# The first attention of an eight-core decoder kernel rewritten: scores from 32-row slices in float32, and the exponential's correction summed by TensorE

**Trace summary.** How to read it: one execution, slowest core, us unless ns; L and a number is a source line. 1 busy time by engine, 2 the same in 40 slices (tenths; PEclk the granted TensorE clock), 3 DMA queues, 4 the chain that set the end, 5 groups by cost and what they waited for, 6 DMA issues and landing times.

```text
span 261.8 us, 3616 instructions; the slowest of 8 cores (253.2 to 261.8 us)
## 1 busy us (share of the span) xinstructions
PE 214.9 (82%) x1278; PEld 161.9 (62%) x1287; DVE 177.6 (68%) x368; ACT 108.7 (42%) x212; POOL 136.1 (52%) x113
## 2 busy tenths in 40 slices
PE   4396889876997877878999974978996998888875
PEld 1144578775763333677999943647962786666654
DVE  0429678888426656286777787278845658999993
ACT  2305156552020543624343370528431636676641
POOL 9206952888870000799999999930000005565520
PEclk9659599998569999999999998899999999999999
DMA  6985330000046000033345533540000001778600
GB/s 137 248 254 201 120 123 1 0 3 0 1 138 234 33 0 0 3 120 121 123 149 172 162 120 120 161 184 18 3 3 0 0 3 38 218 234 247 225 4 21
DMA packets 10589, 25.78 MB, mean 98 GB/s; under 512 B 1593, under 2 KB 2763, under 8 KB 10443
## 3 DMA queue, kind: packets, MB, share of 16 engines
q1 hardware_dynamic: 9867, 23.35, 28.6%
q10 hardware_dynamic: 704, 2.20, 2.8%
HBM read 25.42 MB, written 0.13 MB: 98 GB/s over the span
## 4 chain that ended last, share of the span: by engine, by line
PE 46%; DVE 26%; ACT 9%; issue 9%; DMA 5%; POOL 4%; SPq 0%; ACTq 0%; DVEq 0%
PE PS L227 7%; PE PS L331 6%; PE PS L230 6%; PE PS L228 6%; PE PS L670 5%; DMA WA<-in_w 5%; PE PS L458 4%; DVE m_hidden L1600 4%; ACT W_high L197 3%; DVE QKN L875 3%; POOL PR L766 2%; POOL TT L758 2%; DVE PR L898 2%; DVE PR L896 2%; PE PS L619 1%
## 5 line engine op out<-in xcount | busy, mean ns | idle before, releaser
L205 POOL TENSOR_TENSOR W_low<-W,W_high 128x768 fp32r<-128x768 f32 x43 | 79.7, 1854 | 60.5 <-ACT W_high L197 57.9
L331 PE MATMUL PS<-filler 128*128 128x512 bf16 x140 | 43.7, 432 | 17.4 <-DVE mv L365 5.6
L331 PEld LDWEIGHTS PS<-filler 128*128 128x128 bf16 x149 | 14.4, 110 | 35.6 <-DVE mv L365 8.8
L195 POOL TENSOR_SCALAR W_high<-W 128x768 fp32r<-128x768 f32 x32 | 27.3, 852 | 12.2 <-DMA W<-in_moe_w 12.2
L670 PE MATMUL PS<-V,PR 128*128 128x64 f32 x160 | 23.2, 300 | 2.4 <-POOL PR L766 2.4
L670 PEld LDWEIGHTS PS<-V,PR 128*128 128x128 f32 x160 | 22.4, 218 | 4.0 <-POOL PR L766 3.6
L227 PE MATMUL PS<-m_YT_high,W_high 128*128 128x256 f32 x72 | 19.3, 291 | 2.4 <-DVE PS L1326 2.4
L227 PE MATMUL PS<-W_high,m_YT_high 128*128 128x512 f32 x36 | 15.2, 421 | 4.8 <-issue 3.8
L228 PE MATMUL PS<-m_YT_high,W_low 128*128 128x256 f32 x72 | 18.4, 279 | 0.0
L205 DVE TENSOR_TENSOR W_low<-W,W_high 128x768 fp32r<-128x768 f32 x11 | 17.2, 1563 | 1.5 <-ACT W_high L197 1.0
L197 ACT ACTIVATE W_high<-W 128x768 fp32r<-128x768 f32 x22 | 17.3, 836 | 1.3 <-DMA W<-in_moe_w 1.2
(11 more groups left out here) (229 smaller groups left out, 538.9 us busy)
## 6 DMA issues: line engine op xcount, KB each, us to landing
W<-in_moe_w SPq DMA_DIRECT2D x27, 768.0 KB, 5.3
WA<-in_w ACTq DMA_DIRECT2D x1, 1024.0 KB, 6.3
WA<-in_w SPq DMA_DIRECT2D x1, 512.0 KB, 11.9
WA<-in_w ACTq DMA_DIRECT2D x1, 512.0 KB, 12.8
R<-in_rows SPq DMA_DIRECT2D x1, 512.0 KB
PR<-in_masks_in ACTq DMA_DIRECT2D x1, 384.0 KB, 7.2
X<-in_x SPq DMA_DIRECT2D x1, 256.0 KB, 5.5
GU<-in_fside SPq DMA_DIRECT2D x1, 256.0 KB, 10.5
```

The costliest lines, as they stand in the source:

```text
L195: eng.tensor_scalar(hi, raw, 1.0, 0.0, ALU.mult, ALU.add).then_inc(s_whp, 1)
L205: eng.tensor_tensor(WL[:, tile % HELD, :], W[:, tile % RAW, :], WH[:, tile % HELD, :].bitcast(F32), ALU.subtract).then_inc(s_wld if by_dve ...
L331: pe.matmul(PS[:, bank, :], filler[:, 0:P], filler[:], start=True, stop=True, skip_group_check=True)
```

**Old kernel.**

| what | value |
|---|---|
| median of three executions | 261.91 us |
| span of the profiled execution | 261.8 us |
| cores of that execution | 253.2 to 261.8 us |
| first attention, from the end of its weights' transfer to the last residual (chain of waits) | 13.1 to 79.0 us |
| TensorE busy | 214.9 us (82%) |
| VectorE busy | 177.6 us (68%) |
| GpSimd busy | 136.1 us (52%) |
| ScalarE busy | 108.7 us (42%) |

**Reference program.**

```python
q = (x @ wq).reshape(B, S, H, D)
k = (x @ wk).reshape(B, S, H, D)
v = (x @ wv).reshape(B, S, H, D)
q = apply_rope(q)
k = apply_rope(k)
scores = jnp.einsum('bqhd,bkhd->bhqk', q, k) / math.sqrt(D)
causal = jnp.triu(jnp.full((S, S), -jnp.inf, dtype=x.dtype), k=1)
attn = jax.nn.softmax(scores + causal[None, None, :, :], axis=-1)
out = jnp.einsum('bhqk,bkhd->bqhd', attn, v).reshape(B, S, E)
return out @ wo
...
x = x + _L0_attn_ref(_layernorm(x, axis=-1), L0_attn_wq, L0_attn_wk, L0_attn_wv, L0_attn_wo)
```

**Change tried.** The weights of queries and keys come with each head's columns twice, the second time rolled by half a head, so that a projection straight into rows (feature by token) and one product with a table of cosines and sines hold both terms of the turn. Keys are summed by one product with a matrix `twice`; scores are float32 products over the 32 rows of a head, four heads to a block of 128 rows. The stacks, their splitting and their transposes are gone. The exponential is E plus twice a correction: with F = (E + 1) / 2, VectorE makes (T - 1) F in PSUM and then (that + 1) F, and TensorE sums E with the values and the correction with twice the values. GpSimd has one pass for a pair in place of two. The transfer of the weights is in blocks, the small tables are one transfer that comes later, masks come as bfloat16, and three weight tiles (before: five) are split ahead of the attention. The second attention's function keeps what it did; its memsets come after the first attention. Cut to its core:

```diff
-BEFORE = 5
+BEFORE = 3
...
-            act.dma_start(masks_raw, masks_in).then_inc(s_masks, 16)
-            act.dma_start(WA[:, :, 2 * D:], w0[:, :, 2 * D:]).then_inc(s_w0v, 16)
+            act.dma_start(turn_table[:], turns).then_inc(s_turns, 16)
+            act.dma_start(packed[:], masks_in).then_inc(s_masks, 16)
 
...
-            sp.dma_start(WA[:, :, 0:2 * D], w0[:, :, 0:2 * D]).then_inc(s_w0, 16)
+            for b in range(BLOCKS):
+                c = slice(2 * P * b, 2 * P * b + 2 * P)
+                sp.dma_start(WA[:, :, c], w0[:, :, c]).then_inc(s_wqk[b], 16)
+            sp.dma_start(WA[:, :, V0:W0], w0[:, :, V0:W0]).then_inc(s_w0v, 16)
             sp.dma_start(GU[:], fside.rearrange("(t p) d -> p t d", p=P)).then_inc(s_q, 16)
...
-            for dst, src in ((RW0, router0.rearrange("(k p) e -> p k e", p=P)), (BI0, moe0_bias),
-                             (XW, xw), (XB, xb), (R1, rows1.partition_broadcast(P)),
-                             (RW1, router1.rearrange("(k p) e -> p k e", p=P)), (RB1, rbias1.partition_broadcast(P))):
-                sp.dma_start(dst[:], src).then_inc(s_small, 16)
-            sp.dma_start(B20[0:T0, :], moe0_b2).then_inc(s_small, 16)
 
             for t in range(0, TILES, 2):
+                if t == RAW:
+                    sp.dma_start(SM[:], smalls).then_inc(s_small, 16)
+                    sp.dma_start(B20[0:T0, :], moe0_b2).then_inc(s_small, 16)
                 if t >= RAW:
 
...
-            pool.memset(QKN[:, :, :, :, ROWS:SLOT].bitcast(F32), 0.0).then_inc(s_pad, 1)
-            for zeros in (QT, *nmT):
-                pool.memset(zeros[:].bitcast(F32), 0.0).then_inc(s_zero, 1)
+            pool.memset(V2[:].bitcast(F32), 2.0).then_inc(s_twos, 1)
             pool.wait_ge(s_const, 16)
+            halves = ident.rearrange("p (j i r) -> p j i r", j=HB, i=2)
+            pool.tensor_tensor(twice[:].rearrange("p (j i r) -> p j i r", j=HB, i=2),
+                               halves[:, :, 0:1, :].to_broadcast([P, HB, 2, DH]),
+                               halves[:, :, 1:2, :].to_broadcast([P, HB, 2, DH]), ALU.add).then_inc(s_twice, 1)
             pool.tensor_copy(identb[:], ident).then_inc(s_cast, 1)
-            pool.tensor_copy(head_r[:], const("head")).then_inc(s_cast, 1)
-            pool.wait_ge(s_masks, 16)
-            for k, (a, b) in MASKS.items():
-                pool.tensor_copy(masks[k][:], masks_raw[:, a:b]).then_inc(s_cast, 1)
+            pool.tensor_copy(first_r[:], const("first")).then_inc(s_cast, 1)
+            for b in range(BLOCKS):
+                pool.memset(nmS[b][:].bitcast(F32), 0.0).then_inc(s_gaps, 1)
             split_early(pool, range(BEFORE))
 
-        CAST = 2 + len(MASKS)
+        CAST = 2
 
 
         s_st = sem("ln_statistics")
...
+                def project(b):
+                    pe.wait_ge(s_wqk[b], 16)
+                    if b >= 2:
+                        pe.wait_ge(s_rope, b - 1)
+                    for i in range(2):
+                        c = 2 * P * b + P * i
+                        mm = product(pe, PS[:, proj_bank(b), S * i:S * i + S], lambda k: WA[:, k, c:c + P],
+                                     lambda k: YT[:, k, :])
+                    mm.then_inc(s_proj, 1)
+                def sum_keys(b):
+                    pe.wait_ge(s_rope, b + 1)
+                    if b == 0:
+                        pe.wait_ge(s_twice, 1)
+                    else:
+                        pe.wait_ge(s_kd, b)
+                    pe.matmul(PS[:, DUP, 0:S], twice[:], AB[:, b, 0, :], start=True, stop=True,
+                              skip_group_check=True).then_inc(s_dup, 1)
+                def by_query(b):
+                    if b:
+                        pe.wait_ge(s_max, 2 * b)
+                    for j in range(HB):
+                        pe.matmul(twice_masked(PS[:, j, 0:3 * P]), identb[:],
+                                  masks["diag_q"].unsqueeze(1).to_broadcast([P, 2, P]), start=True, stop=False,
+                                  skip_group_check=True)
+                    pe.wait_ge(s_kd, b + 1)
+                    for qa, n_k, c in ((0, P, 0), (P, S, P)):
+                        for j in range(HB):
+                            rows = head_rows(j)
+                            mm = pe.matmul(PS[:, j, c:c + n_k], AB[rows, b, 1, qa:qa + P], KD[rows, b, 0:n_k],
+                                           start=False, stop=True, skip_group_check=True)
+                    mm.then_inc(s_s1, 1)
+                def turn_maxima(b):
+                    pe.wait_ge(s_nl, b + 1)
+                    if b:
+                        pe.wait_ge(s_nc, b)
+                    for t in range(NT):
+                        mm = pe.transpose(PS[:, TURN, P * t:P * t + P],
+                                          nmS[b][:, t, :, :].rearrange("p j r -> p (j r)").bitcast(F32), ident)
+                    mm.then_inc(s_nt, 1)
...
+                def by_key(j):
+                    b, first = j // 2, 2 * (j % 2)
+                    if j == 0:
+                        pe.wait_ge(s_v, 2 * NT)
+                        pe.wait_ge(s_rope, BLOCKS)
+                    elif j < 3:
+                        pe.wait_ge(s_max, 2 * BLOCKS)
+                    else:
+                        pe.wait_ge(s_b, j - 2)
+                    z = scores(j)
+                    for i in range(2):
+                        pe.matmul(twice_masked(z[:, i, :]), identb[:],
+                                  masks["diag_k"].unsqueeze(1).to_broadcast([P, 2, P]), start=True, stop=False,
+                                  skip_group_check=True)
+                    pe.wait_ge(s_nc, b + 1)
+                    for qa, c in ((0, 0), (P, S)):
+                        for i in range(2):
+                            rows = head_rows(first + i)
+                            pe.matmul(z[:, i, c:c + S - qa], first_r[rows, 0:1].to_broadcast([QUAD, P]), nmT[b][rows, qa:S],
+                                      start=False, stop=False, skip_group_check=True)
+                    for ka, qa, c in ((0, 0, 0), (P, P, S)):
+                        for i in range(2):
+                            rows = head_rows(first + i)
+                            mm = pe.matmul(z[:, i, c:c + S - qa], KD[rows, b, ka:ka + P], AB[rows, b, 1, qa:S],
+                                           start=False, stop=True, skip_group_check=True)
+                    mm.then_inc(s_s2, 1)
+                values_of = V[:].rearrange("p t h c -> p t (h c)")
+                twice_values = V2[:].rearrange("p t h c -> p t (h c)")
+                def values(j):
+                    if j == 0:
+                        pe.wait_ge(s_nc, BLOCKS)
+                    pe.wait_ge(s_b, j + 1)
+                    for i in range(2):
+                        h = 2 * j + i
+                        c = slice(VW * h, VW * h + VN)
+                        for qt, kt, p0 in ((0, 0, 0), (1, 0, P), (1, 1, 2 * P)):
+                            pe.matmul(PS[:, 6 + qt, c], FE[:, j % BUFS, i, p0:p0 + P], values_of[:, kt, c],
+                                      start=kt == 0, stop=False, skip_group_check=True)
+                        for qt, kt, p0 in ((0, 0, 0), (1, 0, P), (1, 1, 2 * P)):
+                            mm = pe.matmul(PS[:, 6 + qt, c], FC[:, j % CORRECTIONS, i, p0:p0 + P], twice_values[:, kt, c],
+                                           start=False, stop=kt == qt, skip_group_check=True)
+                    mm.then_inc(s_av, 1)
+                keep_clock(pe, FILL_BANK, 3)
+                turn(pe)
+                project(0)
+                project(1)
+                sum_keys(0)
+                pe.wait_ge(s_masks, 16)
+                pe.wait_ge(s_cast, CAST)
+                by_query(0)
+                project(2)
+                sum_keys(1)
+                by_query(1)
...
+                project(0)
+                project(1)
+                sum_keys(0)
+                pe.wait_ge(s_masks, 16)
+                pe.wait_ge(s_cast, CAST)
+                by_query(0)
+                project(2)
+                sum_keys(1)
+                by_query(1)
+                turn_maxima(0)
+                project(3)
+                sum_keys(2)
+                by_query(2)
+                turn_maxima(1)
+                project_values()
+                sum_keys(3)
+                by_query(3)
+                turn_maxima(2)
+                by_key(0)
+                by_key(1)
+                by_key(2)
+                turn_maxima(3)
+                for j in range(PAIRS):
+                    if j + 3 < PAIRS:
+                        values(j)
+                        by_key(j + 3)
+                    elif j + 3 == PAIRS:
+                        pe.wait_ge(s_b, PAIRS - 2)
+                        quant_weights_pe(pe)
+                        values(j)
+                    else:
+                        pe.wait_ge(s_b, min(j + 2, PAIRS))
+                        keep_clock(pe, 4, 3)
```

(203 more changed lines are left out.)

573 lines of the change are left out of this document (202 added, 371 removed).

**Forecast.** The prediction took the first attention as a serial stretch, its pairs paced by TensorE; 6 (front) + 1 (pairs) + 2 (drain) = 9 us less, 1 us back in the quantised stage, gave 254 us, range 247 to 261.

**After the run.** The edit cost 7.9% of the run time.

The changed kernel takes 282.9 us (282.28 to 285.61) where the kernel before takes 261.85 us in the same comparison: 1.0786 times as long, with a 95% interval of 1.0691 to 1.0881. It was forecast at 254 us. In some executions of every kernel here the cores of a part of the chip are granted a lower clock and take some per cent longer; the ratios are of executions without that, and where a run has none, only its stages are compared.

What follows compares the result with a forecast made beforehand.

Steps and rivals of the forecast that it cites:

- The first attention as the head of a serial chain: First attention, ending near 79 us: every later stage waits for it, so time saved should reach the end almost whole.
- The front: End of the weights' transfer (13.1 us) to the first exponential (42.7 us): exponential near 37 us, 6 us sooner.
- VectorE's two passes of a pair: Pairs of heads in the first attention: one GpSimd pass and its wait go, VectorE falls from about 2.8 to 2.4 us.
- TensorE sets the pace of the pairs: Pairs of heads in the first attention: TensorE paces at near 3 us a pair, so only 0 to 2 us gained.
- The drain: First attention after 62 us, clock 0.60 before: less filler and a higher clock make it 2 us shorter.
- 1 us back from GpSimd beside VectorE in the quantised stage: Quantised stage: GpSimd's weight splits and memsets now run beside VectorE's work, costing 1 us.
- Every later stage the same: Stages after the first attention: unchanged, so time saved in it reaches the end almost whole.
- The strongest way to a slower kernel: Front and pairs: 32-row products don't overlap, run at lower clock, each part grows about 5 us; 270 us; slower 0.08.

**Why the prediction was wrong.**

- **The first attention as the head of a serial chain: right.** Each stage after it moved with its end.
- **The front, forecast 6 us shorter with the first exponential near 37 us: right in kind, too small.** The 42.7 us that the forecast starts from is the second exponential; the first was at 41.0 us, and it came to 31.7 us, 9.3 us sooner on the slowest cores (30.0 to 41.0 us before and 29.8 to 31.7 us after over the eight). The projections, forecast 1 to 2 us sooner, began at 9.1 to 10.0 us instead of 10.1 to 14.4 us.
- **VectorE's two passes of a pair, forecast to fall from 2.8 to 2.4 us: right in kind, too small.** They took 2.64 us on average before and 1.91 us after. As TensorE now set the pace, that was worth nothing.
- **TensorE sets the pace of the pairs: right. At near 3 us for a pair: wrong, and this is the step that failed.** A pair took 6.44 us, on a TensorE that was never idle. For the full clock it was near: with four filler products of zeros added to each of the middle pairs the clock stayed at 1.00, a pair took 4.31 us, and 3.43 us of that was the pair's own work, so 3.0 of the 6.44 us are the clock's. But it was priced at a clock that this work doesn't get. **The main cause of the slower kernel is that in the pairs the clock granted to TensorE falls to 0.50 (1.2 GHz) on all eight cores and stays there for over 40 us, in the one stage where the change had made TensorE the bound.** From the first exponential to the end of the attention it took 59.2 us where it took 38.0 us before; that is 21.2 us more, against 9.3 us won in the front. With the clock held up by that filler the attention ended at 75.9 to 77.9 us instead of 87.0 to 90.8 us, though it had more to do. The same clock did far less harm before: a core that had 0.50 through its pairs took 4.42 us for each, at full clock a pair took some 3.1 us, and it ended at 78.6 us where the others ended at 71.5 to 78.9 us.
- **What holds the clock down** is the stream of products itself, not their amount: with the value products 128 columns wide instead of 64 (more work, the same result) it came back to 0.81 or 1.00, and the attention ended at 71 to 81 us, not 87 to 91 us (at 71.1 to 73.9 us on the four cores at 1.00, so even there hardly sooner than the 71.5 to 78.9 us of the kernel before); with the scores over 128 rows instead of 32 it came back as well, to 0.88 or more; with the correction's products left out (less work) it stayed at 0.50. With filler only in TensorE's wait before the first values, the pairs began at 1.00 and fell to 0.50 while TensorE was busy for 7.5 of 8 us, and on one core of the changed kernel the clock fell ahead of that wait. So the wait may set when the clock falls, but it falls without it. How the narrow value products and the 32-row scores share it wasn't measured, and no run here tried both remedies, or one of them with the memsets moved, in one kernel. The Trainium skill ("TensorE: Matmul & The Clock Gate", Part 1) lets sustained activity release the throttle and idling bring it back. The trace agrees on idling (on one core of the kernel before the clock fell with TensorE idle from 36 to 40 us) and not on activity: here the clock stayed at 0.50 with TensorE busy for 19.00 of 19 us, and the measurement decides.
- **The drain, forecast 2 us shorter by a higher clock: wrong, for the same reason.** The clock was 0.50 until 88 us on the slowest core. From the first product of the sixth pair's values to the end of the attention it took 19.6 us, where it took 16.8 us before.
- **1 us back from GpSimd beside VectorE in the quantised stage: right in kind, far too small.** It was 4.9 us. A memset of 3.51 us held up a VectorE operation of 0.17 us, so that it took 3.37 us, and TensorE stood idle meanwhile and came back at 0.50. With the memsets later the stage took 24.0 us again. The Trainium skill ("SBUF — State Buffer", "Who interferes with whom") has the port pair that VectorE and GpSimd share as an exclusive lock for a whole instruction; the trace agrees: the memset ended at 95.32 us and the operation at 95.34 us.
- **Every later stage the same: wrong by 3.0 us in the first mixture.** There the clock was 0.81 to 0.86 from 152 to 172 us on all cores, where the slowest core before had 1.00 through most of that stage. Why it is granted less after a slower attention wasn't settled.
- **The strongest way to a slower kernel that the forecast named (products over 32 rows that don't overlap and run at the lower clock, 270 us) had the clock right and the overlap wrong**: products over 32 rows do overlap, 1.39 us at 1.2 GHz against 2.86 us over 128 rows. Its price for the clock, 5 us a part, was far too low; doubling 3 us in each of eight pairs would have been 24 us.

In numbers: -9.3 (front) + 21.2 (pairs and drain) + 4.9 (memset) + 3.0 (mixture's clock) - 1.0 (rest) = +18.8 us of span.

**What to carry to other kernels.**

When a change makes TensorE the bound of a stage, price its products at both levels of the clock, and look in the profile at the granted clock of stretches with the same kind of products: the drain of the kernel before, value products with filler at 0.60, was such a stretch, and so was one whole core in the middle of its pairs. Read all cores, not the slowest alone. A TensorE that is busy all the time may still be at 0.50. Where the granted clock is low, try wider products (64 to 128 columns added 0.11 us to a group of 1.47 us here) and read the clock again. Keep a long GpSimd memset away from the point at which VectorE starts a chain of small operations that everything waits for.

**What the runs showed of the hardware.**

- With 0.50 granted and TensorE of core 0 busy from 43 to 79 us without a gap, the clock did not rise.
- The rows show a third level of the granted clock, 0.81, beside 0.50 and 1.00. It takes groups of cores for long stretches, others in each run: with the wide value products it was 0.81 in 20 to 30 us on cores 0, 1, 4 and 5 and 1.00 on 2, 3, 6 and 7. The first mixture took 57.2 us on the four and 52.4 us on the others. With filler in the pairs six cores (0 to 3, 6 and 7) had it from 180 us on, and paid 6 to 8 us; without the correction's products only cores 4 and 5 had it there. This hides much of what the first attention won, and is why the totals of the runs say less than their stages. The Trainium skill ("TensorE: Matmul & The Clock Gate", Part 1) describes a peak-current limit that takes the whole die to 13/16 of the clock when three or more of its four cores run dense matmuls; 13/16 is 0.8125, and the level in the rows agrees. The groups don't: four, six or two cores had it at a time, and the measurement decides.
- Float32 products over two 32-row slices in turn took 1.39 us at 0.50, and over all 128 rows with the same columns 2.86 us: 2.06 times the speed.
- On one core of the kernel before, the clock fell to 0.50 between 38 and 40 us, with TensorE busy for 0.00 us from 36 to 40 us, and stayed there from 40 to 74 us, with TensorE busy for all of 42 to 74 us.
